# Half of the tokens' first expert work issued inside the stages before it

### What does this kernel compute?

```python
x = x + _L0_attn_ref(_layernorm(x), ...)
x = x + _L0_xattn_ref(ctx_512, _layernorm(x), ...)
x = x + _L0_ffn_ref(_layernorm(x), ...)
x = x + _L1_attn_ref(_layernorm(x), ...)
x = x + _L1_xattn_ref(_layernorm(x), ctx_512, ...)
x = x + _L1_ffn_ref(_layernorm(x), ...)

def _L0_ffn_ref(x, gate_w, w1, w2, shared_w1, shared_w2):   # E = 16, I = 176, TOP_K = 6, IS = 352
    xf = x.reshape(-1, 256)
    shared_out = _silu_and_mul(xf @ shared_w1.T) @ shared_w2.T
    probs = jax.nn.softmax(xf @ gate_w.T, axis=-1)
    routing_weights, selected = jax.lax.top_k(probs, TOP_K)
    combine = jnp.zeros((T, E)).at[jnp.arange(T)[:, None], selected].add(routing_weights)
    gate_up = jnp.einsum('th,eoh->teo', xf, w1)
    act = _silu_and_mul(gate_up)
    moe_out = jnp.einsum('te,tei,ehi->th', combine, act, w2)
    return moe_out + shared_out
```

### Which lines change?

For the first half of the tokens, the transposes, the router and the first three half chunks (n = 0, 1, 2: the three shared expert chunks) leave `experts` and are issued by each engine inside the last batch of attention 0 and the end of the cross stage. The feed-forward's first five chunks run in a new order, `FIRST_ORDER`. The three gates go to three banks, and the router works by halves. The weights' first load waits on something earlier. In attention 1, the last batch's query and key projections move from before the score steps to the first two of them, with their rotation on VectorE. Buffers of the phases are laid out anew, so that the early ones overlap only with what is already used up. The amount of matmul work stays.

```diff
+        FIRST_ORDER = ((0, 0), (1, 0), (2, 0), (0, 1), (1, 1), (2, 1), (3, 0), (4, 0), (3, 1), (4, 1))
+        EARLY = 3
...
-        def half_chunk(last, u):
-            return (u % RING, u // RING) if last else (u // 2, u % 2)
+        def half_chunk(i, last, u):
+            if last:
+                return u % RING, u // RING
+            return FIRST_ORDER[u] if isinstance(i, int) and i == 0 else (u // 2, u % 2)
+        def next_split(i, last, u):
+            if last:
+                return u + 2 if u + 2 < RING else None
+            if u % 2 or isinstance(i, int) and i == 0 and u < 2 * RING - 6:
+                return None
+            return u // 2 + 2
+        def gate_bank(n):
+            return 2 * (n - 1) if isinstance(n, int) and n in (1, 2) else 4
...
-                sp.wait_ge(x_done, 8 * stage)
+                if l == 0:
+                    sp.wait_ge(gate_ready, NB)
+                else:
+                    sp.wait_ge(merged_o_copied, GROUPS)
+                    sp.wait_ge(kv_rotated, 1)
...
                         if at == (0, 1) and 1 <= b <= NB:
                             scaled(0, b - 1)
+                        if at == (0, 1) and b == NB - 1:
+                            for c in range(EARLY):
+                                split_lo(0, c, c)
+                        if at == (0, 1) and b == NB:
+                            weight_shared(0, 0)
+                            router_probabilities(0, 0)
+                            act_low(0, 0, 0)
                         if at == (1, 0) and 1 <= b <= NB:
                             add_out(0, b - 1)
                             norm_statistics(1, b - 1)
+                        if at == (1, 0) and b == NB:
+                            weight_shared(0, 1)
                         if at == (1, 1) and 0 <= b < NB:
                             v.wait_ge(pe_o, b + 1)
                             v.wait_ge(gate_ready, b + 1)
                             v.scalar_tensor_tensor(flat(og[:, b % 2]), sgate[:, b, :], 1.0, ps[:, value_bank(0, b), :], ALU.add, ALU.mult).then_inc(og_ready, 1)
+                        if at == (1, 1) and b == NB - 1:
+                            tokens_low(0, 0)
                         if at == (1, 2) and 1 <= b <= NB:
                             normalise(1, b - 1)
                             bilinear(b - 1)
                             norm_statistics(2, b - 1)
+                        if at == (1, 2) and b == NB - 1:
+                            router_maxima(0, 0)
+                        if at == (1, 2) and b == NB:
+                            act_low(0, 1, 1)
...
             def attention1():
-                for b in range(NB):
-                    project1(b)
+                for b in range(NB - 1):
+                    for j in range(2):
+                        project1(b, j)
                 for turn in range(HALVES + 4):
                     for k in range(3):
                         n = 3 * turn + k
                         if n < STEPS:
                             row_max(n)
+                        if n < 2:
+                            project1(NB - 1, n)
...
+                weight_shared(l, 2)
+                if l == 0:
+                    tokens_low(0, 1)
+                    router_choice(0, 0)
+                act_low(l, 2, 2)
+                split_lo(l, 3, 3)
+                router_maxima(l, 1)
...
                 copy_transposed(UNITS - 1, 0)
+                split_lo(1, 0, 0)
                 copy_transposed(UNITS - 1, 1)
+                tokens_low(1, 0)
+                split_lo(1, 1, 1)
+                split_lo(1, 2, 2)
                 add_output(NB - 1)
+                router_maxima(1, 0)
                 normalise(5, NB - 1)
+                weight_shared(1, 0)
+                tokens_low(1, 1)
+                router_probabilities(1, 0)
+                act_low(1, 0, 0)
+                weight_shared(1, 1)
+                router_choice(1, 0)
+                act_low(1, 1, 1)
...
+                    if b == NB - 1:
+                        a.wait_ge(p_done, STEPS)
+                        for c_ in range(EARLY):
+                            split_hi(0, c_, c_, 0)
+                        spread_rows(0)
+                        tokens_high(0, 0)
+                    if b == NB:
+                        logit_exponentials(0, 0)
+                        silu(0, 0, 0)
+                        silu(0, 1, 1)
+                        act_high(0, 0, 0)
+                        silu(0, 2, 2)
+                        a.preload_act_table_set(LN_EXP)
...
+                    if b == NB:
+                        act_high(0, 1, 1)
...
+                    if w >= UNITS - EARLY:
+                        split_hi(1, w - UNITS + EARLY, w - UNITS + EARLY, 0)
+                spread_rows(1)
                 copy_transposed(UNITS - 1, 0)
                 copy_transposed(UNITS - 1, 1)
+                tokens_high(1, 0)
                 contexts(UNITS - 1)
+                copy_logits(1, 0)
                 norm(5, NB - 1)
+                logit_exponentials(1, 0)
+                silu(1, 0, 0)
+                tokens_high(1, 1)
+                silu(1, 1, 1)
+                act_high(1, 0, 0)
+                silu(1, 2, 2)
+                copy_logits(1, 1)
+                act_high(1, 1, 1)
...
+                        if b == NB - 1 and at == (0, 2):
+                            tokens_turned(0, 0)
+                        if b == NB and at == (0, 2):
+                            up_half(0, 1, 0, False, 1)
+                            down_half(0, 0, 0, False, 0)
+                            up_half(0, 2, 0, False, 2)
+                            down_half(0, 1, 0, False, 1)
                         if 0 <= b < NB and at == (1, 0):
                             mixed_values(b, 2)
                             mixed_values(b, 3)
+                        if b == NB - 1 and at == (1, 0):
+                            router_logits(0, 0)
+                            gate_half(0, 0, 0, False, 0)
                         if c < NB and at == (1, 0):
                             gate_inner(c)
                         if c < NB and at == (1, 1):
...
                                 pe.wait_ge(const_loaded, 16)
                             pe.wait_ge(sq_ready, b + 1)
                             mm(ps[:, value_bank(0, b), :], k("block_ones"), sq[:, :], True, True).then_inc(pe_ss, 1)
+                        if b == NB - 1 and at == (1, 2):
+                            logits_by_token(0, 0)
+                            up_half(0, 0, 0, False, 0)
+                            gate_half(0, 1, 0, False, 1)
+                            gate_half(0, 2, 0, False, 2)
...
+                        if n < 2:
+                            query_or_key(NB - 1, n)
                         if n == 1:
+                            turned(NB - 2)
+                        if 2 <= n < STEPS + 2:
...
+            def tokens_turned(l, hf):
+                if (l, hf) == (0, 0):
+                    pe.wait_ge(gate_ready, NB)
+                if (l, hf) == (1, 0):
+                    pe.wait_ge(rope_products, 6 * UNITS)
+                if (l, hf) == (1, 1):
+                    pe.wait_ge(logits_shifted, 2 * l + 1)
+                for kk in range(KD):
+                    for t in range(4):
+                        pe.wait_ge(norm_done, 2 * norm_seq(2 + 3 * l, 2 * hf + t // 2) + t % 2 + 1)
+                        last = pe.transpose(ps[:, 2 * kk + hf, 128 * t:128 * t + 128], xn[:, 4 * hf + t, 128 * kk:128 * kk + 128], ident)
+                    last.then_inc(pe_ffn_xt, 1)
+            def router_logits(l, hf):
+                pe.wait_ge(xt_lo, 4 * l + 2 * hf + 2)
+                if hf:
+                    pe.wait_ge(logits_shifted, 2 * l + 1)
+                else:
+                    pe.wait_ge(router_w_in, 16 * (l + 1))
+                for kk in range(KD):
+                    for part in range(2):
+                        for q in range(4):
+                            last = mm(ps[32 * q:32 * q + 32, router_bank(l, hf), 256:384], router_w[:, kk, :], token_half(part, kk, hf)[:, 128 * q:128 * q + 128].bitcast(F32),
+                                      kk + part == 0, kk + part == 2)
+                last.then_inc(pe_logits, 1)
...
+            def gate_half(l, n, i, last, u):
+                slot, hf = half_chunk(i, last, u)
+                pe.wait_ge(w_lo[l], i * RING + slot + 1)
+                if not isinstance(n, int) or n >= EARLY:
+                    pe.wait_ge(silu_done[l], n)
+                three(gate_bank(n), slot, 0, hf).then_inc(pe_gate_part[l], 1)
+            def up_half(l, n, i, last, u):
+                slot, hf = half_chunk(i, last, u)
+                if not isinstance(n, int) or n > 1:
+                    pe.wait_ge(weighted[l], n - 1)
+                three(5 + u % 2, slot, 256, hf).then_inc(pe_up_part[l], 1)
+            def down_half(l, n, i, last, u):
```

(169 more changed lines are left out.)

273 lines of the change are left out of this document (110 added, 163 removed).

### What did one profiled run look like?

The page is one execution under the profiler, slowest core; times in us unless marked ns, Lnnn a source line. Parts: engine busy times, 40 slices in busy tenths (PEclk is TensorE's granted clock), DMA queues, the critical chain, the costliest instruction groups (busy, mean ns, idle before and its releaser), DMA issues.

```text
span 990.5 us, 14037 instructions
## 1 busy us (share of the span) xinstructions
PE 934.6 (94%) x5316; PEld 717.0 (72%) x5316; DVE 617.1 (62%) x1156; ACT 423.4 (43%) x1061; POOL 104.7 (11%) x128
## 2 busy tenths in 40 slices
PE   7998589999999898999989999999997899999997
PEld 5665367888888686666767777777765678888886
DVE  2546555666666754466568868778684656666664
ACT  4633244333333436678333443434433443333342
POOL 2100100000000131000123322223220000000000
PEclk9997789999999996699999999999999899999999
DMA  4000031111100050000510000000001211111001
GB/s 161 2 1 1 22 107 48 48 48 49 50 29 1 1 212 0 1 2 1 191 56 1 1 2 1 1 1 2 1 1 33 99 48 51 53 53 50 16 1 43
DMA packets 12248, 36.79 MB, mean 37 GB/s; under 512 B 1920, under 2 KB 4192, under 8 KB 11424
## 3 DMA queue, kind: packets, MB, share of 16 engines
q1 hardware_dynamic: 12160, 36.02, 10.8%
q0 software_dynamic: 32, 0.01, 0.0%
HBM read 34.98 MB, written 1.05 MB: 36 GB/s over the span
## 4 chain that ended last, share of the span: by engine, by line
PE 89%; ACT 5%; DVE 4%; issue 1%; DMA 0%; POOL 0%; SPq 0%; ACTq 0%; DVEq 0%
PE ps L1085 81%; PE ps L1598 3%; PE ps L1243 3%; ACT Q L922 1%; DVE xn L408 1%; PE ps L1386 1%; PE ps L1096 0%; DVE stats L400 0%; ACT probs_q L1003 0%; DVE P L474 0%; DMA xb_w<-in_xb_w 0%; ACT silu_g L958 0%; ACT whi L937 0%; DVE X L456 0%; PE ps L1208 0%
## 5 line engine op out<-in xcount | busy, mean ns | idle before, releaser
L960 ACT ACTIVATE h_hi<-weighted_h 128x512 fp32r<-128x512 f32 x100 | 63.2, 632 | 156.3 <-DVE weighted_h L576 156.3
L1085 PE MATMUL ps<-xTh,whi 128*128 128x512 f32 x400 | 124.3, 392 | 2.6 <-ACT silu_g L958 2.6
L1085 PE MATMUL ps<-xTh,wlo 128*128 128x512 f32 x400 | 123.3, 390 | 0.0
L1085 PE MATMUL ps<-xTl,whi 128*128 128x512 f32 x400 | 123.2, 389 | 0.0
L578 DVE TENSOR_TENSOR h_lo<-weighted_h,h_hi 128x512 fp32r<-128x512 f32 x100 | 69.2, 692 | 69.8 <-ACT h_hi L960 69.8
L573 DVE TENSOR_TENSOR shared_gate<-silu_g,row_shares 128x512 f32<-128x512 f32 x88 | 60.9, 692 | 62.4 <-ACT silu_g L958 62.3
L958 ACT ACTIVATE silu_g<-ps 128x512 f32<-128x512 f32 x100 | 59.6, 596 | 78.8 <-PE ps L1085 78.5
L1085 PE MATMUL ps<-xT,merged_q 128*128 128x256 f32 x384 | 92.1, 384 | 0.0
L1085 PEld LDWEIGHTS ps<-xTh,whi 128*128 128x128 f32 x400 | 74.2, 188 | 20.3 <-issue 5.5
L1077 POOL TENSOR_TENSOR latent_rot<-rope_buf 128x256 f32<-128x256 f32 x96 | 68.5, 734 | 186.0 <-DVE rope_buf L658 186.0
L1085 PEld LDWEIGHTS ps<-xTh,wlo 128*128 128x128 f32 x400 | 75.1, 188 | 15.8
(11 more groups left out here) (184 smaller groups left out, 1569.0 us busy)
## 6 DMA issues: line engine op xcount, KB each, us to landing
raw<-in_ffn SPq DMA_DIRECT2D x50, 384.0 KB, 3.1
wx<-in_wx SPq DMA_DIRECT2D x4, 2048.0 KB, 9.9
cx<-in_cx SPq DMA_DIRECT2D x1, 1536.0 KB, 6.6
X<-in_x SPq DMA_DIRECT2D x4, 256.0 KB, 4.8
kvc<-in_kvc SPq DMA_DIRECT2D x1, 1024.0 KB, 14.3
out<-X SPq DMA_DIRECT2D x4, 256.0 KB, 2.2
wqkv<-in_wqkv SPq DMA_DIRECT2D x1, 768.0 KB, 6.8
wqkv<-in_wqkv SPq DMA_DIRECT2D x1, 512.0 KB, 5.5
```

The costliest lines, as they stand in the source:

```text
L960: a.activation(h_hi[:, u % 2, :], weighted_h[:, u % 2, :], ACT.Copy).then_inc(act_hi[l], 1)
L1085: return pe.matmul(o, l, r, start=start, stop=stop, skip_group_check=True)
```

### How long did it take before?

| | |
|---|---|
| median time | 987.74 us (987.69 to 1538.79, 3 runs) |
| profiled execution, its own time | 992.71 us |
| its span | 990.5 us |
| TensorE matmul busy (PE) | 934.6 us, 94% |
| VectorE busy (DVE) | 617.1 us, 62% |
| ScalarE busy (ACT) | 423.4 us, 43% |
| mean granted TensorE clock | 0.955 |
| share of PE in the chain that ended last | 89% |

### What was predicted before the run?

TensorE bounds the feed-forwards but waits on a ScalarE and VectorE chain in the stages before them. Attention 0's 10 us, the cross stage's 7 and attention 1's 4 make 21: 987.7 - 21 = about 967 us, range 956 to 978.

### Faster or slower?

The kernel now needs 2.6% less time.

The changed kernel takes 962.38 us (median of 4 runs, 959.77 to 964.97), the kernel before 988.11 us beside it: a ratio of 0.9741, 95% interval 0.9707 to 0.9775. One execution of the kernel before, at 1538.79 us, was slow and is left out of the ratio. The profiled execution took 964.97 us, its span 963.2 us against 990.5 us.

A forecast was written before the change was run, and what follows sets the result against it.

The forecast's parts named there:

- attention 1 gives 4 us: First score steps of attention 1: moved projections fill waits of 1.85 and 2.05 us, clock may stay up; 4 us.
- the end of attention 0 gives 10 us net: Attention 0's end: holes wide enough for the moved matmuls, 1 to 3 us delay against 1 to 3 us won; 10 us.
- The 48 moved matmuls: Per layer, three gates and ups and two downs moved into TensorE's holes, worth about 11.5 us, from 30 in 7.46 us.
- The delay: Attention 0's end: router logits ahead of the squares' sum, and VectorE copies and products inside the chain, cost 1 to 3 us.
- the end of the cross stage gives about 7 us: Run-up to the second feed-forward: TensorE continuous from about 764 us, winning the idle and low-clock part, about 7 us.
- The strongest way to the other side: Inserted work lengthens the chains, low clock doubles 48 matmuls' cost, both stages win nothing: about 990 us; no separate chance.

### Why was the prediction right, and where it wasn't?

Forecast were 967 us and a range of 956 to 978 us; it became 962.38 us, from 988.11. TensorE's work stayed the same. The time fell because work was put into its waits in three places and because, with that, the granted clock fell less often: by the profile, 10.8 us of the 27.3 us are idle time and 16.5 us are busy time for the same work. The largest single piece, 12 to 13 us of the 27.3, is not from the early expert work: it is attention 1, where the granted clock no longer stays at 0.50 for 35 us. With only that part of the change on the kernel before, the stage between the first projections and the cross stage fell from 132.97 to 120.89 us, and the kernel from 993.07 to 982.12 us.

In what follows the fourth gate is the first group of expert matmuls behind the three half chunks that are now issued early.

- That attention 1 gives 4 us, as the moved projections fill two waits and the clock may stay up, was the step that was mis-sized: it gave 13.4 us in the trace. It counted the waits (1.85 and 2.05 us) and gave the clock nothing. The trace before already held the price: the clock was at 0.51 from 380 to 415 us, and four score steps took 17.76 us there. With 7.3 us of useless matmuls put into the same two waits, and nothing moved, the clock stayed at 1.00, the same four steps took 10.94 us, and the stage was 11.0 us shorter. In the changed kernel waits of 0.90, 0.90 and 1.89 us came back between the steps, yet the clock fell only for some microseconds (0.87 and 0.79 in the two stretches of 5 us from 375 to 385 us), so how much waiting it takes stays open. The Trainium skill, page "TensorE: Matmul & The Clock Gate", section "What's actually happening", says that the default state is throttled and that activity releases the throttle. The run with useless matmuls agrees, 1.00 against 0.51; but in the kernel before TensorE was busy in 33.20 of the 35 us and the clock still stayed at 0.51, and why it stayed so long is open.
- That the end of attention 0 gives 10 us net was near: its stretch, from the third sum of squares to the fourth gate, became 12.3 us shorter. The parts were off both ways. The 48 moved matmuls were put at 11.5 us; the 30 matmuls in 7.46 us that this was worked out from give 11.9. The delay was put at 1 to 3 us and was 4.9 us (from the third sum of squares to the last output 20.32 us, before 15.46 us), and 3.9 us of it had come by the fourth sum of squares, since the router and a gate stand ahead of that one. Against this, TensorE's idle time in the stretch fell from 12.9 to 5.5 us, and its busy time from 31.9 to 27.0 us for the same work, at a clock of 0.89 instead of 0.74. With all of the early work behind the stage instead, the stretch took 47.8 us, not 32.5, with 15.8 us idle and a clock of 0.75.
- That the end of the cross stage gives about 7 us came out at 9.0 us from the last output to the fourth gate, 8.4 us with the stage ahead of it counted in. Held back until the last layer norm, the early work gave all of it back: 24.5 us instead of 15.3 us, with 4.5 us idle and a clock of 0.86 where the changed kernel has no wait and 1.00.
- Not in the forecast: GpSimd's clearing of vpad, the attention's padded values, went, and with it 2.1 to 2.5 us of attention 1's start. Put back, it made four products of VectorE take 4.65 us instead of 1.38 us again.
- Nor was this: 3.2 and 2.9 us were given back in the two feed-forwards. The new buffer of the first half's tokens starts at byte 49184 of the partition, an odd multiple of 32. Moved by 32 bytes it gave back 2.2 us in each. The rest, 0.9 and 0.6 us, was not isolated; the changed kernel has a wait of 0.35 us for silu at 138.26 us that the one before hasn't.

In the traces the gain is 27.3 us, 6 more than the 21 forecast: 9 us too little for attention 1, 4 us too little for the two stage ends and 2.5 us for the clearing stand against 6 us for the slower feed-forwards, 3 us more of low clock before the third sum of squares than in most other executions, and 0.7 us in small stretches. So the total is nearer than its parts: that the feed-forwards gave back 6 us which the forecast did not have was luck. The timed gain is 25.7 us.

The strongest way to the other side, in which the chains grow as much as the work fills and the low clock doubles the inserted work, came true in small part: the chain grew by 4.9 us, and the first gate ran at 0.50 from 113 to 115 us. But the clock was 0.98 from 115 to 135 us, where TensorE now has work, and before it was 0.50 to 0.77 from 110 to 130 us.

### What carries over to other kernels?

Read the clock's row beside a wait: two waits of 2 us cost 11 us here, because the 35 us behind them ran at 1.2 GHz. Work that is already in the program should be moved into such waits, inside the last chain and not behind it: behind attention 0 the same work cost 15.3 us more. And when buffers are laid out anew, look at the mean duration of the same matmuls before and after, and at the start addresses of their operands.

### What did the runs show of the hardware?

- With its 128x512 moving operand in a buffer that starts at byte 49184, an odd multiple of 32, the twelve matmuls of a gate and up took 2.80 us (199.97 to 202.77 in the changed kernel) against 2.72 us from the other buffer (204.16 to 206.88). The six down matmuls right behind them, which read other tiles, took 1.39 us against 1.36 us. With the buffer moved by 32 bytes all took 2.72 and 1.36 us. Only these two addresses were tried.
- A GpSimd clearing that only writes held up VectorE: one product of 128x256 took 3.68 us instead of 0.41 us and went on when the clearing had ended. The Trainium skill, page "SBUF — State Buffer", section "Terms", says that VectorE and GpSimd share a port pair that is held for the full instruction, so that the loser fully blocks; the trace agrees with that: 4.65 us for the four with the clearing, 1.38 us without.
- The low clock comes in different places from execution to execution. The same TensorE instructions gave a third sum of squares at 98.0, 98.2, 99.3, 100.9 and 106.4 us in five profiles of the changed kernel and its variants.
